# Graph kernel: layer-2 selections brought back from DRAM instead of made again, and part of the counting moved from layer 1 to layer 2

**Profile.** The page is one execution under the profiler, slowest core; times in us unless marked ns, Lnnn a source line. Parts: engine busy times, 40 slices in busy tenths (PEclk is TensorE's granted clock), DMA queues, the critical chain, the costliest instruction groups (busy, mean ns, idle before and its releaser), DMA issues.

```text
span 943.5 us, 15908 instructions
## 1 busy us (share of the span) xinstructions
PE 695.6 (74%) x3890; PEld 494.7 (52%) x3934; DVE 650.9 (69%) x2312; ACT 510.1 (54%) x1337; POOL 672.1 (71%) x710
## 2 busy tenths in 40 slices
PE   4377666677777996689676767666678878789994
PEld 1365555455566664575544545444556546555552
DVE  7976666688888887545876768678876433345885
ACT  9379898988888663324962368442432111143123
POOL 6677777777777777736777777777777777727771
PEclk9986787799999998799886677886888777799998
DMA  6112222222222222711221442222222222219951
GB/s 183 50 52 54 57 60 59 52 64 60 60 66 63 64 71 57 241 52 48 54 54 53 162 130 58 58 56 57 62 58 67 62 60 61 62 35 238 249 139 47
DMA packets 79593, 76.31 MB, mean 81 GB/s; under 512 B 45243, under 2 KB 67438, under 8 KB 79502
## 3 DMA queue, kind: packets, MB, share of 16 engines
q0 software_dynamic: 23552, 48.31, 19.9%
q1 hardware_dynamic: 55518, 26.46, 11.2%
q10 hardware_dynamic: 432, 0.47, 0.1%
HBM read 61.29 MB, written 13.90 MB: 80 GB/s over the span
## 4 chain that ended last, share of the span: by engine, by line
PE 32%; DVE 20%; ACT 17%; issue 14%; POOL 10%; DMA 4%; DVEq 3%; ACTq 0%; POOLq 0%
POOL msg L479 9%; DVE counts L902 7%; PE ps L1211 6%; ACT away L521 6%; PE ps L1387 5%; ACT hot_src L524 5%; PE ps L1293 4%; ACT scratch L530 4%; PE ps L1216 4%; DMA msg<-h_rows,src_i 3%; DVE hot_dst L865 3%; DVE sel L764 3%; DVEq L840 2%; PE ps L1227 2%; PE ps L1291 2%
## 5 line engine op out<-in xcount | busy, mean ns | idle before, releaser
L479 POOL DMA_INDIRECT msg<-h_rows,src_i x323 | 306.8, 950 | 112.5 <-issue 89.6
L479 POOL DMA_INDIRECT msg<-in_x_rows,src_i x323 | 307.1, 951 | 104.8 <-issue 89.9
L1211 PE MATMUL ps<-sel,msg 128*128 128x96 f32 x1292 | 289.4, 316 | 35.5 <-DMA msg<-h_rows,src_i 27.0
L1211 PEld LDWEIGHTS ps<-sel,msg 128*128 128x128 f32 x1292 | 241.0, 233 | 105.4 <-issue 80.7
L902 DVE TENSOR_TENSOR counts<-ps,counts 128x300 f32 (+16 forms) x368 | 176.4, 479 | 114.8 <-issue 56.0
L1216 PE MATMUL ps<-zeros 128*128 128x256 bf16 x646 | 204.8, 317 | 33.6 <-ACT sums L548 18.0
L764 DVE TENSOR_SCALAR sel<-iota,key,w 128x96 f32<-128x96 f32 x646 | 208.6, 349 | 16.4 <-PE ps L1211 3.3
L521 ACT ACTIVATE away<-iota,srcmod 128x128 f16<-128x128 f16 x407 | 162.5, 399 | 71.6 <-PE ps L1227 38.2
L1227 PE MATMUL ps<-hot_dst,hot_src 128*128 128x300 bf16 (+16 forms) x339 | 113.3, 334 | 57.1 <-DVE counts L902 47.2
L524 ACT ACTIVATE hot_src<-away 128x128 bf16<-128x128 f16 x407 | 125.9, 309 | 12.9
L865 DVE TENSOR_SCALAR hot_dst<-iota,ckey 128x300 bf16<-128x300 f16 (+16 forms) x339 | 107.3, 316 | 0.4
(11 more groups left out here) (175 smaller groups left out, 626.3 us busy)
## 6 DMA issues: line engine op xcount, KB each, us to landing
counts_dram<-counts SPq DMA_DIRECT2D x2, 4000.0 KB, 16.1
counts<-counts_dram SPq DMA_DIRECT2D x10, 800.0 KB, 11.4
msg<-in_x_rows,src_i POOLq DMA_INDIRECT x323, 2.5
msg<-h_rows,src_i POOLq DMA_INDIRECT x323, 2.5
y_rows<-hot_all SPq DMA_DIRECT2D x25, 96.5 KB
nodes_t<-in_x SPq DMA_DIRECT2D x25, 64.0 KB
h_rows<-h_nm SPq DMA_DIRECT2D x25, 64.0 KB
out_y<-h_nm SPq DMA_DIRECT2D x23, 64.0 KB
```

The lines of the kernel that those rows point to most:

```text
L479: pool.indirect_dma_start(msg[:, step % MSGS, :], None, rows, bass.IndirectOffsetOnAxis(src_i[:, t:t + 1], 0))\
L1211: T.matmul(ps[:, bass.ds(column, COLS)], msg[:, step % MSGS, :], sel[:, step % SELS, :], start=False, stop=False, skip_group_check=True).t ...
```

**Old kernel.**

- time, median of 3 runs: 944.74 us (944.65 to 945.05)
- the profiled execution: 945.27 us, its span 943.5 us
- PE busy: 695.6 us (74%)
- DVE busy: 650.9 us (69%)
- ACT busy: 510.1 us (54%)
- POOL busy: 672.1 us (71%)
- HBM read, written: 61.29 MB, 13.90 MB

**Task.**

```python
def _rgcn_conv(x, src, dst, edge_type, edge_weight, W, root, bias):
    xj = x[src]
    m = jnp.zeros((xj.shape[0], W.shape[2]), dtype=x.dtype)
    for r in range(W.shape[0]):
        mask = (edge_type == r).astype(x.dtype)[:, None]
        m = m + mask * (xj @ W[r])
    m = m * edge_weight[:, None]
    out = jax.ops.segment_sum(m, dst, num_segments=x.shape[0])
    return out + x @ root + bias
...
h = jax.nn.relu(_rgcn_conv(x, src, dst, edge_type, ew, W1, root1, b1))
h = _rgcn_conv(h, src, dst, edge_type, ew, W2, root2, b2)
...
x = _layernorm(x + <h of the two layers>, axis=-1)
...
msg = jnp.concatenate([node_feat[src], node_feat[dst]], axis=-1)
edge_feat = msg @ W + b
agg = jax.ops.segment_sum(edge_feat, dst, num_segments=node_feat.shape[0])
return jax.nn.sigmoid(agg) + jax.nn.softplus(node_feat)
...
x = _layernorm(x + <that>, axis=-1)
```

**Patch.** Each set of four selections is written to a new DRAM tensor `sel_dram` while layer 1 runs, and layer 2 reads the set back into the same 12 buffers, which are refilled in sets of four; DVE makes no selection for layer 2. Before DVE overwrites a buffer in layer 1 it also waits until the set in it has been stored. The counts that lay in four of five steps of layer 1 from step 224 to 298 are gone from there; in layer 2 counts lie in four of five steps instead of three, and the clearing of a `counts` region goes on every second step instead of every third. So 136 of the counts lie in layer 1 instead of 196, and the first 4 MB store lies in layer 2. SP's list of stores and loads is ordered by steps.

```diff
--- before.py
+++ after.py
@@ -30,6 +30,8 @@
 MSGS = 24
 SELS = 12
 LEAD = 8
+SET = 4
+SET_RING = SELS // SET
 GROUP = 17
 GROUPS = TILES // GROUP
 assert GROUPS * GROUP == TILES
@@ -64,7 +66,7 @@
 FED = 24
 OFFSETS = 16
 GAP_JOBS = 12
-CLEAR_EVERY = 3
+CLEAR_EVERY = 2
 AFTER = 12
 LATE_BLOCKS = 21
 NODE_RING = 3
@@ -100,6 +102,7 @@
 
 HOT = min(before_tile(STRIDE), 4 * GROUP)
 STEPS = 2 * (TILES - HOT)
+SETS = -(-(TILES - HOT) // SET)
 
 
 def at_step(layer, tile):
@@ -125,11 +128,11 @@
     if s < START + 3 * HOT:
         many = 1
     elif later < 0:
-        many = 1 if later < -24 and s % 5 else 0
+        many = 0
     elif later == 0:
         many = GAP_JOBS
     else:
-        many = 1 if later % 5 in (1, 2, 4) else 0
+        many = 1 if later % 5 else 0
     for n in range(min(many, COUNTED - tile)):
         JOB_LIST.append((s, "counts", tile))
         tile += 1
@@ -219,6 +222,8 @@
     ALU, ACT, AX = mybir.AluOpType, mybir.ActivationFunctionType, mybir.AxisListType
 
     h_rows = nc.dram_tensor("h_rows", (NP, FEAT), fp32, kind="Internal").ap()
+
+    sel_dram = nc.dram_tensor("sel_dram", (SETS, P, SET * COLS), fp32, kind="Internal").ap()
     y_rows = nc.dram_tensor("y_rows", (NP, 3 * FEAT + 2), bf16, kind="Internal").ap()
     counts_dram = nc.dram_tensor("counts_dram", (KEPT, P, BLOCKS, REGION), fp16, kind="Internal").ap()
 
@@ -349,7 +354,9 @@
         s_bad, s_bad_t, s_bad_r, s_bad_u, s_ok = (
             sem("s_bad"), sem("s_bad_t"), sem("s_bad_r"), sem("s_bad_u"), sem("s_ok"))
         s_msg = [sem(f"s_msg{k}") for k in range(MSGS)]
-        s_sel, s_used, s_opened = sem("s_sel"), sem("s_used"), sem("s_opened")
+        s_sel, s_used = sem("s_sel"), sem("s_used")
+        s_kept = [sem(f"s_kept{n}") for n in range(SET_RING)]
+        s_back = [sem(f"s_back{n}") for n in range(SET_RING)]
         s_tail, s_read = sem("s_tail"), sem("s_read")
         s_o, s_h, s_hst, s_turn, s_ht = sem("s_o"), sem("s_h"), sem("s_hst"), sem("s_turn"), sem("s_ht")
         s_xt = [sem(f"s_xt{n}") for n in range(NODE_RING)]
@@ -425,24 +432,58 @@
                 sp.wait_ge(s_cadd, JOB_OF["counts", END[k] - 1] + 1)
                 sp.dma_start(counts_dram[k, :, :, :], counts[k % 2][:, :, GUARD:GUARD + REGION]).then_inc(s_cst, 16)
 
-            stored = 0
-            for n, c in enumerate(ORDER1):
-                ready = LATE_CHUNK if c == 0 else CLOSE[next(j for j in range(BANKS) if c in CHUNKS[j])]
-                if stored < KEPT and COUNT_STEPS[END[stored] - 1] <= at_step(0, ready):
-                    store_counts(stored)
-                    stored += 1
+            def keep_set(g):
+
+                many = min(SET, GAP - SET * g)
+                at = SET * g % SELS
+                sp.wait_ge(s_sel, SET * g + many)
+                sp.dma_start(sel_dram[g, :, 0:many * COLS], sel[:, at:at + many, :].rearrange("p s c -> p (s c)"))\
+                    .then_inc(s_kept[g % SET_RING], 16)
+
+            def bring_set(g):
+
+                many = min(SET, GAP - SET * g)
+                at = SET * g % SELS
+                sp.wait_ge(s_used, GAP + max(SET * (g + 1) - SELS, 0))
+                sp.dma_start(sel[:, at:at + many, :].rearrange("p s c -> p (s c)"), sel_dram[g, :, 0:many * COLS])\
+                    .then_inc(s_back[g % SET_RING], 16)
+
+            def store_hidden(n):
+                c = ORDER1[n]
                 sp.wait_ge(s_h, n + 1)
                 sp.dma_start(h_rows[c * P:(c + 1) * P, :], h_nm[:, c, :]).then_inc(s_hst, 16)
                 if n + NODE_RING < BLOCKS:
                     sp.wait_ge(s_o, n + 1)
                     ahead, place = ORDER1[n + NODE_RING], n % NODE_RING
                     sp.dma_start(nodes_t[:, place, :], x[:, ahead * P:(ahead + 1) * P]).then_inc(s_xt[place], 16)
-            for k in range(stored, KEPT):
-                store_counts(k)
-
-            for c in range(BLOCKS):
+
+            def store_y(c):
                 sp.wait_ge(s_y, c + 2)
                 sp.dma_start(y_rows[c * P:(c + 1) * P, :], y_wide[:, c, :]).then_inc(s_yst, 16)
+
+            closed = {c: CLOSE[j] for j in range(BANKS) for c in CHUNKS[j]}
+            for s in range(-LEAD, GAP + AFTER):
+                for g in range(SETS):
+                    if min(SET * g + SET, GAP) - 1 == s + LEAD:
+                        keep_set(g)
+                for k in range(KEPT):
+                    if COUNT_STEPS[END[k] - 1] + 2 == s and s < GAP:
+                        store_counts(k)
+                for n, c in enumerate(ORDER1):
+                    if s == (LATE_CHUNK + 3 if c == 0 else closed[c] + 5) - HOT:
+                        store_hidden(n)
+            for n in range(SET_RING):
+                sp.wait_ge(s_kept[n], 16 * len(range(n, SETS, SET_RING)))
+            for s in range(GAP, STEPS + AFTER + 4):
+                for g in range(SETS):
+                    if GAP + max(SET * (g + 1) - SELS, 0) == s:
+                        bring_set(g)
+                for k in range(KEPT):
+                    if max(COUNT_STEPS[END[k] - 1] + 2, GAP) == s:
+                        store_counts(k)
+                for c in range(BLOCKS):
+                    if s == at_step(1, closed[c]) + 13 + CHUNKS[-1].index(c) if c in CHUNKS[-1] else s == at_step(1, closed[c]) + 13:
+                        store_y(c)
 
             def store_chunk(n):
                 c = END3[n]
@@ -758,9 +799,10 @@
 
             def select(step):
 
-                t = HOT + step % (TILES - HOT)
+                t = HOT + step
                 if step >= SELS:
                     dve.wait_ge(s_used, step - SELS + 1)
+                    dve.wait_ge(s_kept[step // SET % SET_RING], 16 * (step // SELS))
                 V.tensor_scalar(sel[:, step % SELS, :], iota[:, 0:COLS], key[:, t:t + 1], w12[:, t:t + 1],
                                 ALU.is_equal, ALU.mult).then_inc(s_sel, 1)
 
@@ -978,7 +1020,7 @@
                 for t in range(HOT, TILES + AFTER):
                     step = at_step(layer, t)
                     if t < TILES:
-                        if FED <= step + LEAD < STEPS:
+                        if FED <= step + LEAD < GAP:
                             select(step + LEAD)
                         for i in JOB_AT.get(step, ()):
                             if i + HOT_LEAD < len(JOB_LIST):
@@ -1206,9 +1248,13 @@
                     skip_runtime_bounds_check_because="clamped to this range where it is worked out")[1]
 
             def add_tile(step, column):
-                pe.wait_ge(s_sel, step + 1)
+                layer, n = step // GAP, step % GAP
+                if layer == 0:
+                    pe.wait_ge(s_sel, step + 1)
+                elif n % SET == 0:
+                    pe.wait_ge(s_back[n // SET % SET_RING], 16 * (n // SELS + 1))
                 pe.wait_ge(s_msg[step % MSGS], 16 * (step // MSGS + 1))
-                T.matmul(ps[:, bass.ds(column, COLS)], msg[:, step % MSGS, :], sel[:, step % SELS, :],
+                T.matmul(ps[:, bass.ds(column, COLS)], msg[:, step % MSGS, :], sel[:, n % SELS, :],
                          start=False, stop=False, skip_group_check=True).then_inc(s_used, 1)
 
             def keep_busy(j):
```

**Predicted.** The prediction took POOL's gathers, about 1.25 us a tile, to bound both layers; 944.7 us less 5.4 us of idle time at the change of layers plus a 1.2 us allowance gave 940.5 us, between 938.8 and 946.5.

**Outcome.** Slower: a run takes 1.2% more time than it did.

The changed kernel takes 956.1 us (median of 4 runs, 955.17 to 957.96), beside 944.89 us for the kernel before: ratio 1.0123, 95% interval 1.0104 to 1.0141. The profiled execution after is 957.96 us, its span 956.2 us (before: 943.5). Lines have moved: the gathers are line 520 now, the selections line 806, the additions into a bank line 1257, DVE's additions of counts line 944, the products of counts on PE line 1273.

The account below looks back on a forecast made before the run.

Parts of the forecast that it names:

- the gathers set the pace: Both layers: a gather of 0.95 us plus 0.28 us of issue gives about 1.25 us a tile, whatever DVE does.
- the added counts cost only if PE falls some 20 tiles behind: Layer 2: the added counts, like the bytes sent out and back, cost only if PE falls some 20 tiles behind POOL.
- an allowance of 1.2 us: 1.2 us taken back for a lower clock of a PE with less to do and a short stall in layer 2.
- The selections not made again: DVE's selections for layer 2, half of 208.6 us: off the path and by themselves worth nothing.
- the last addition of that layer was to start near 415 us: Change of layers: without late counts PE follows the gathers; start near 415 instead of 420.23 us, 5.4 us off POOL's idle time.
- The way to slower that was named: Layer 2: sets queue behind both 4 MB stores, POOL stalls some 5 us at each, 949 us; chance of slower 0.17.

**Why the prediction was wrong.**

The forecast was 940.5 us, faster; the kernel took 956.1 us, 1.2% slower than before (1.0104 to 1.0141).

The main cause: the 60 counts that left layer 1 are made in layer 2, where they hold up PE through DVE until POOL, which sets the pace, has to wait for message buffers. With the new job list and the closer clears alone, all selections still made by DVE, the kernel took 980.25 us; with the sets alone (selections stored in DRAM and brought back by fours) and the old job list it took 944.23 us, no change. In the changed kernel POOL stalled for 17.8 us in layer 2, where it had not stalled before.

Point by point:

- The forecast said that the gathers set the pace, 1.25 us a tile, whatever DVE does, and that the added counts cost only if PE falls some 20 tiles behind. The condition was right, and it came true; the pace holds only while PE is less than 20 tiles behind. The step that failed is the term for it: an allowance of 1.2 us for a lower clock and a short stall in layer 2, where the stalls alone were 17.8 us. The headroom was not read from the trace before the forecast: before, PE needed 1.37 us a tile from 590 to 720 us and was already 11 tiles behind at 720 us, and the counts ended just in time, the last product at 713.5 us (760.9 us in the changed kernel).
- The selections not made again were called off the path and worth nothing. Right with the old job list: 944.23 beside 944.1 us, while DVE's busy time fell from 650.9 to 576.3 us. With the new job list they are worth 24 us (980.25 beside 956.1 us), because DVE is then on the path. What an operation is worth off the path depends on what else is moved onto its engine.
- With no counts late in layer 1, the last addition of that layer was to start near 415 us, 5.4 us earlier. Right: it starts at 414.24 instead of 420.23 us. Of these 6.0 us 4.4 reach the first gather of layer 2 (422.3 for 426.7). Most of the rest is given back to PE's clock, which had been foreseen: the eight matmuls of each of the last two blocks took 1.89 and 1.45 us there, 1.06 us for a block before, at a mean granted clock of 0.76 of 2.4 GHz from 414 to 421 us, a mix of the two levels of 1.2 and 2.4 GHz, where it was 1.00 from 420 to 426 us before. Ahead of this stretch, from 393 to 403 us, the PE of after waited before every tile, at a mean of 0.63, and the next seven us passed at 0.55; the PE of before was working off its backlog, busy for 7.76 of the 8 us from 412 to 420 us, at 1.00.
- The way to slower that was named: PE stands behind the two 4 MB stores, because the sets queue behind them, and POOL stalls some 5 us at each. The consequence was named, POOL stalling behind PE, and its price of 949 us was too low; the place and the cause were others. With the sets alone and one of the stores in layer 2 there was no stall; in the changed kernel PE shows no wait for a set in all of layer 2, and the stalls came from 656 to 748 us, 35 us and more after the second store had landed. That store has a share all the same: from 600 to 630 us PE fell from 9 to 17 tiles behind, while one of DVE's register loads took 7.5 us beside it instead of 3.6; how much of the 17.8 us that makes was not taken apart. One wait of 8.6 us for a set does show, in the run with three counts in five steps, so late sets are possible; they are not what made this change slower.
- What holds PE: a late count costs DVE 0.65 us for the addition of 475 or 500 columns and 0.35 us for the one-hot, PE's count after next waits for that addition, and from 463 us on DVE stands still for 3.6 us or more for each 16 counts while it loads offsets. With the counts of layer 2 cut to 100 columns the kernel took 939.33 us, with the offset loads left out 939.93 us, both without a stall and close to the forecast. So it takes the width and the loads together to make the stalls; without either there is none. How much of it is DVE's own time, how much PE's own (the narrow counts shorten its products too), how much hand-over between the engines and how much PE's lower clock (a mean of 0.72 from 590 to 720 us, before 0.80) was not taken apart.
- Fewer counts in a step did not help: with three in five steps, up to the end of layer 2, the kernel took 965.16 us, since PE was then 22 tiles behind at the last gather and the start of layer 3 waited for it.

**What to carry to other kernels.**

A ring of buffers hides an engine that is too slow until the ring is full, and then every further microsecond is paid: here 17.8 us of stalls made layer 2's gathers 17.7 us longer. Before work is moved beside a pace-setting engine, read from the trace how far the consumer runs behind at the worst point and how much slower than the pace it is there: 11 of 20 tiles at 1.37 us against 1.25 us was little room for 60 more jobs. Cost the stretch where the jobs will lie, not their mean: the 60 counts that were moved have 275 to 350 columns, but they push the widest ones, of 475 and 500, to the end of a longer and denser row, and there an addition took 0.65 us, where the mean of all is 479 ns.

**What the runs showed of the hardware.**

Loads of registers on DVE from a tile in SBUF: in layer 2 of the changed kernel nine of the loads of 16 registers took 3.60 to 3.70 us, some 225 ns a register, and DVE did nothing meanwhile. The Trainium skill, page "Runtime: NRT & Kernel Launch", section "Instruction fetch mechanics", gives about 200 ns a register for such loads; the trace agrees for these nine, although the page speaks of loads from HBM. It does not agree for all: the dense tiles' offsets, loaded by line 893 from the same tile, took 1.10 us for 16 registers, 69 ns each:

```profile
L882 DVEq TENSOR_LOAD <-off_i x26: 525/1398/10275, 51.6 to 756.8; - x26
L893 DVEq TENSOR_LOAD <-off_i x5: 341/1103/1106, 53.4 to 295.4; - x5
```

In all eight traces the loads of 16 registers that start at a multiple of 16 offsets in the tile (those of the dense tiles and of the first region of `counts`) took 1.1 to 1.6 us, and all others, of the regions that begin at offsets 181, 265 and 331, 3.60 us or more. No run moved a region's start, so it is not shown that the start is the reason; if it is, an estimate from these rows is some 2.5 us less for each of those loads.

Not expected: a load that begins while a 4 MB store is under way lasts until about the store's end. The eight traces hold 13 such loads; they took 4.2 to 10.3 us and ended 15.7 to 18.3 us after the store was issued, where the stores of the kernels before and after took a median of 16.1 us from issue to landing. In the changed kernel the load beside the second store (609 to 624 us on DVE, line 882 for the load itself):

```profile
L882 DVEq TENSOR_LOAD <-off_i x1: 7469/7469/7469, 614.9 to 614.9; - x1
```

```profile
622.48 0.60 DVE L944 TENSOR_TENSOR counts<-ps,counts 128x425 f32 x1 [10.56 <-issue]
...
623.23 0.51 PE L1273 MATMUL ps<-hot_dst,hot_src 128*128 128x425 bf16 x1 [7.60 <-DVE counts L944]
```

The store was issued at 604.7 us and took about 16 us, so it ended near 621 us; the load ended at 622.4 us. Beside the first store a load took 10.3 us, and in the kernel before 6.7 and 5.3 us beside its two. That the store is what stretches it was not tested by itself; with the sets alone the load at 486.2 us, where the first store no longer lay, took 3.6 us.
